# Four adjacent positions of a sequence on one partition, with the adjacency permuted to match

### Which function is being tuned?

```python
h = relu(layernorm(x))                      # x: 8 x 1024 x 128
h = relu(adj @ (h @ Wg0 + bg0))
h = relu(adj @ (h @ Wg1 + bg1))             # adj: 1024 x 1024
for p in 1..4:                              # windows of p positions
    last = lstm_last(Wih[p-1], Whh[p-1], ..., windows of p adjacent positions of h)
    h[:, arange(1024 // p) * p + p - 1] = last
x = x + h
h = relu(layernorm(x))
agg = A_hat @ h                             # A_hat: adj + I, scaled by degrees
h = relu(batchnorm(agg @ W1.T + b1))        # 256 features, moments over all 8 x 1024 rows
x = x + batchnorm(h @ W2.T + b2)            # the same
```

### Which lines change?

A partition now holds four adjacent positions of each half: position t lies in half t // 512, on partition (t % 512) // 4, in tile t % 4 of that half. A load or store of a half has then 2 KB in one piece in DRAM for each partition, where it had four pieces of 512 B. Rows and columns of the adjacency are permuted on the host in laying out the inputs, as the transpose already is. `state` is laid out by tile (four blocks of 258 columns), so that a transposed tile is still 128 adjacent columns. The copies between orders follow: `last_features` cuts its second half 172 + 336 + 4 where it was 4 + 504 + 4, and a step that keeps two runs copies them one by one.

```diff
+EACH = RUNS // TPC
+BLOCK = EACH * RUN
+def tile_order():
+    return [CH * c + TPC * p + i for c in range(NC) for i in range(TPC) for p in range(P)]
+def state_column(r):
+    return (TPC - 1 - r % TPC) * BLOCK + r // TPC
...
-        state = place("state", [P, TW])
+        state = place("state", [P, TW + EACH])
...
-        in_order = state[:, :].rearrange("p (a r) -> p r a", r=RUNS)
+        def in_order(runs):
+            at = state_column(runs[0])
+            if len(runs) == 1:
+                return state[:, at:at + EACH * (RUN - 1) + 1:EACH].unsqueeze(1)
+            if runs[1] - runs[0] == TPC:
+                return state[:, at:at + BLOCK].rearrange("p (a e) -> p e a", e=EACH)
+            apart = state_column(runs[1]) - at
+            return state[:, at:at + EACH * apart].rearrange("p (e w) -> p e w", w=apart)[:, :, 0:BLOCK:EACH]
...
-                             x[0, c * CH:(c + 1) * CH, :].rearrange("(n p) d -> p n d", p=P)).then_inc(x_first_in[c], 16)
+                             x[0, c * CH:(c + 1) * CH, :].rearrange("(p i) d -> p i d", p=P)).then_inc(x_first_in[c], 16)
...
-                sp.dma_start(xa[:, b, :, :],
-                             x[b].rearrange("(n p) d -> p n d", p=P)).then_inc(...)
+                sp.dma_start(xa[:, b, :, :].rearrange("p (c i) d -> p c i d", c=NC),
+                             x[b].rearrange("(c p i) d -> p c i d", c=NC, p=P)).then_inc(...)
...
-                    sp.dma_start(out[b, c * CH:(c + 1) * CH, :].rearrange("(n p) d -> p n d", p=P),
+                    sp.dma_start(out[b, c * CH:(c + 1) * CH, :].rearrange("(p i) d -> p i d", p=P),
                                  xa[:, b, c * TPC:(c + 1) * TPC, :]).then_inc(y_stored, 16)
...
-                if kept:
-                    by = kept[1] - kept[0] if len(kept) > 1 else 1
-                    first, last = (st.runs.index(r) for r in (kept[0], kept[-1]))
-                    act.activation(in_order[:, kept[0]:kept[-1] + 1:by, :],
-                                   st.by_run(rec)[:, first:last + 1:max(by // st.p, 1), :], ACT.Identity)
+                for runs in [kept] if len(kept) == EACH else [[r] for r in kept]:
+                    first = st.runs.index(runs[0])
+                    act.activation(in_order(runs), st.by_run(rec)[:, first:first + len(runs), :], ACT.Identity)
...
-                while t < end:
-                    a, r = divmod(t, RUNS)
-                    n = min(RUNS - r, end - t)
-                    rows = (end - t) // RUNS if n == RUNS else 1
-                    ins = act.activation(by_run[:, r:r + n, a:a + rows],
-                                         acc[c][:, t - c * CH:t - c * CH + rows * n].rearrange("p (a r) -> p r a", r=n),
-                                         ACT.Relu)
-                    t += rows * n
+                by_tile = acc[c][:, :].rearrange("p (i s) -> p i s", i=TPC)
+                whole = P // EACH
+                for first, end in [(0, EACH)] if c == 0 else [(0, 1), (1, EACH)]:
+                    a, r = divmod(c * CH + TPC * first, RUNS)
+                    n = TPC * (end - first)
+                    rows = whole + (end == 1)
+                    ins = act.activation(by_run[:, r:r + n, a:a + rows].rearrange("p (e i) a -> p e i a", i=TPC),
+                                         by_tile[:, :, 0:P:EACH].unsqueeze(1) if end == 1 else
+                                         by_tile[:, :, 0:EACH * whole].rearrange("p i (a e) -> p e i a", e=EACH)[:, first:end],
+                                         ACT.Relu)
+                first = c
+                a, r = divmod(c * CH + TPC * first, RUNS)
+                n = TPC * (2 - first)
+                ins = act.activation(by_run[:, r:r + n, a + whole].rearrange("p (e i) -> p e i", i=TPC),
+                                     by_tile[:, :, EACH * whole + first:EACH * whole + 2].rearrange("p i e -> p e i"),
+                                     ACT.Relu)
...
-                    dve.tensor_tensor(in_order[:, st.s:RUNS:st.p, :], st.by_run(gate[:, OUT, :]), st.by_run(cell_tanh),
+                    dve.tensor_tensor(in_order(st.runs), st.by_run(gate[:, OUT, :]), st.by_run(cell_tanh),
...
+            def state_tile(n):
+                at = (TPC - 1 - n % TPC) * BLOCK + n // TPC * P
+                return state[:, at:at + P]
...
-                    transposed(turn(g), c, lambda n: state[:, n * P:(n + 1) * P]).then_inc(state_t, 1)
+                    transposed(turn(g), c, state_tile).then_inc(state_t, 1)
...
+    order = tile_order()
-        x=x, adj_t=adj.T, ...
+        x=x, adj_t=adj.T[order][:, order], ...
```

More of the change, by code:

```diff
@@ L373, in _ @@
             for b in range(1, B):
-                sp.dma_start(xa[:, b, :, :],
-                             x[b].rearrange("(n p) d -> p n d", p=P)).then_inc(x_second_in if b == 1 else x_rest_in, 16)
+                sp.dma_start(xa[:, b, :, :].rearrange("p (c i) d -> p c i d", c=NC),
+                             x[b].rearrange("(c p i) d -> p c i d", c=NC, p=P)).then_inc(x_second_in if b == 1 else x_rest_in, 16)
             def stage(coming, front, lstm, ended, back, late):
@@ L499, in last_features @@
                 by_run = h2[:, :].rearrange("p (r a) -> p r a", a=RUN)
-                t, end = c * CH, (c + 1) * CH
-                while t < end:
-                    a, r = divmod(t, RUNS)
-                    n = min(RUNS - r, end - t)
-                    rows = (end - t) // RUNS if n == RUNS else 1
-                    ins = act.activation(by_run[:, r:r + n, a:a + rows],
-                                         acc[c][:, t - c * CH:t - c * CH + rows * n].rearrange("p (a r) -> p r a", r=n),
-                                         ACT.Relu)
-                    t += rows * n
+                by_tile = acc[c][:, :].rearrange("p (i s) -> p i s", i=TPC)
[7 more added lines that the diff above has]
+                                         by_tile[:, :, 0:EACH * whole].rearrange("p i (a e) -> p e i a", e=EACH)[:, first:end],
+                                         ACT.Relu)
+                first = c
[4 more added lines that the diff above has]
+                                     ACT.Relu)
                 ins.then_inc(h2_ready, 1)
@@ L1227, in gate_bias @@
         return b.reshape(MAX_SKIP * GATES, H).T
+    order = tile_order()
     laid = dict(
-        x=x, adj_t=adj.T, wg0=L0_gnn_Wg0, wg1=L0_gnn_Wg1, bg0=L0_gnn_bg0[None, :], bg1=L0_gnn_bg1[None, :],
+        x=x, adj_t=adj.T[order][:, order], wg0=L0_gnn_Wg0, wg1=L0_gnn_Wg1, bg0=L0_gnn_bg0[None, :], bg1=L0_gnn_bg1[None, :],
         wih_t=gate_weights(L0_gnn_Wih), whh_t=gate_weights(L0_gnn_Whh), bih_t=gate_bias(L0_gnn_bih),
```

### What does the profiler show before the change?

How to read it: one execution, slowest core, us unless ns; L and a number is a source line. 1 busy time by engine, 2 the same in 40 slices (tenths; PEclk the granted TensorE clock), 3 DMA queues, 4 the chain that set the end, 5 groups by cost and what they waited for, 6 DMA issues and landing times.

```text
span 712.4 us, 11719 instructions
## 1 busy us (share of the span) xinstructions
PE 672.6 (94%) x3860; PEld 585.6 (82%) x3860; DVE 511.5 (72%) x1241; ACT 325.8 (46%) x715; POOL 80.6 (11%) x64
## 2 busy tenths in 40 slices
PE   7989999799999999999999999999999999999975
PEld 7768888688898889988999899888988988978434
DVE  6867675767478766877677767877687568687675
ACT  5326345434444544543544454453544454532925
POOL 1030021022102030113002300212010002010000
PEclk9999999899999999999999999999999999999997
DMA  8730000000000100000000100010000000002308
GB/s 313 220 77 1 1 1 1 0 1 1 1 0 1 60 1 1 1 31 31 0 0 0 59 0 0 0 59 0 1 2 0 2 1 1 1 1 92 144 0 236
DMA packets 25561, 23.95 MB, mean 34 GB/s; under 512 B 2224, under 2 KB 19504, under 8 KB 25520
## 3 DMA queue, kind: packets, MB, share of 16 engines
q1 hardware_dynamic: 23360, 22.81, 9.8%
q10 hardware_dynamic: 2160, 0.61, 0.4%
HBM read 15.03 MB, written 8.39 MB: 33 GB/s over the span
## 4 chain that ended last, share of the span: by engine, by line
issue 56%; PE 24%; DVE 10%; POOL 5%; ACT 2%; DMA 1%; SPq 0%; POOLq 0%; DVEq 0%; ACTq 0%
PE bank L909 4%; PE bank L911 3%; PE bank L910 3%; PE bank L986 3%; PE bank L971 3%; PE bank L972 3%; POOL norm L347 2%; PE bank L937 2%; POOL rstd L408 2%; DMA xa<-adj_t_dram 1%; ACT cell_tanh L482 1%; DVE rec L693 1%; PE bank L964 1%; DVE cell L682 1%; ACT gate L477 1%
## 5 line engine op out<-in xcount | busy, mean ns | idle before, releaser
L477 ACT ACTIVATE gate<-bank,bias 128x258 f32<-128x258 f32 (+1 forms) x392 | 171.5, 504 | 205.9 <-PE bank L911 205.1
L909 PE MATMUL bank<-state_hi,wih_hi 128*128 128x258 f32 (+1 forms) x392 | 122.4, 312 | 8.7 <-DVE state_lo L590 5.1
L910 PE MATMUL bank<-state_lo,wih_hi 128*128 128x258 f32 (+1 forms) x392 | 118.3, 302 | 0.0
L911 PE MATMUL bank<-state_hi,wih_lo 128*128 128x258 f32 (+1 forms) x392 | 118.2, 302 | 0.0
L971 PE MATMUL bank<-adj_hi,y_hi 128*128 128x512 f32 x256 | 101.5, 397 | 0.4 <-DVE y_hi L588 0.4
L972 PE MATMUL bank<-adj_lo,y_hi 128*128 128x512 f32 x256 | 101.0, 394 | 0.0
L693 DVE TENSOR_TENSOR rec<-gate,cell_tanh 128x258 f32<-128x258 f32 (+1 forms) x104 | 56.2, 540 | 54.5 <-ACT cell_tanh L482 54.5
L909 PEld LDWEIGHTS bank<-state_hi,wih_hi 128*128 128x128 f32 x392 | 74.6, 190 | 13.9 <-DVE state_lo L590 6.0
L482 ACT ACTIVATE cell_tanh<-cell 128x258 f32<-128x258 f32 (+1 forms) x112 | 50.5, 451 | 76.6 <-DVE cell L682 55.7
L910 PEld LDWEIGHTS bank<-state_lo,wih_hi 128*128 128x128 f32 x392 | 74.9, 191 | 2.9 <-issue 0.2
L911 PEld LDWEIGHTS bank<-state_hi,wih_lo 128*128 128x128 f32 x392 | 74.6, 190 | 0.0
(11 more groups left out here) (157 smaller groups left out, 1233.7 us busy)
## 6 DMA issues: line engine op xcount, KB each, us to landing
hidden_scratch<-hb SPq DMA_DIRECT2D x16, 256.0 KB, 2.0
hidden<-hidden_scratch SPq DMA_DIRECT2D x4, 1024.0 KB, 9.0
out_dram<-xa SPq DMA_DIRECT2D x16, 256.0 KB, 3.2
xa<-adj_t_dram SPq DMA_DIRECT2D x7, 512.0 KB, 8.8
xa<-x_dram SPq DMA_DIRECT2D x7, 512.0 KB, 7.2
xa<-x_dram SPq DMA_DIRECT2D x2, 256.0 KB, 3.6
h<-adj_t_dram SPq DMA_DIRECT2D x1, 512.0 KB, 11.2
whh_first_stage<-whh_t_dram SPq DMA_DIRECT2D x2, 256.0 KB, 11.3
```

The costliest lines, as they stand in the source:

```text
L477: act.activation(gate[:, q, st.own], gate_ps[q][:, 0:n], ACT.Tanh if q == CELL else ACT.Sigmoid, bias=bias[:, (st.p - 1) * GATES + q:(st.p ...
L909: pe.matmul(bank, a_hi, b_hi, start=first, stop=False)
L910: pe.matmul(bank, a_hi, b_lo, start=False, stop=False)
L911: return pe.matmul(bank, a_lo, b_hi, start=False, stop=last)
```

### What were the times without the change?

| what | value |
|---|---|
| median of 3 runs | 714.21 us (713.06 to 714.45) |
| the profiled execution's own time | 714.32 us |
| its span in the trace | 712.4 us |
| TensorE matmul busy | 672.6 us, 94% |
| VectorE busy | 511.5 us, 72% |
| ScalarE busy | 325.8 us, 46% |
| DMA packets | 25561; under 2 KB 19504 |
| the last VectorE add (L901) | starts at 705.19 us, takes 0.69 us |
| the sixteen issues of result stores | from 695.89 us over 13.32 us |

### What was predicted before the run?

The DMA engines, not the compute engines, were taken to set the time at the kernel's end. 714.2 - 3.6 (end) - 0.4 (start), with 0 for the middle, gave 710.2 us, range 708.5 to 712.0.

### What happened to the run time?

Run time stayed within half a per cent, down by 0.32%.

The changed kernel takes 712.21 us in the median of 18 runs (710.77 to 713.45) against 714.12 us (712.56 to 716.66) of the kernel before, run beside it. The ratio is 0.9968, with a 95% interval of 0.9959 to 0.9978: 2.3 us faster (1.6 to 2.9).

A forecast was written before the change was run, and what follows sets the result against it.

The forecast's parts named there:

- The stores keep up with the adds: End of kernel: with 2 KB pieces, stores match an add each 0.70 us, 375 GB/s, below 424; 3.6 us less.
- the 2.9 allowed: After the last add: a 2.0 us store landing plus about 0.9 us of issue and closing.
- 512 B pieces are slow: Result stores at the end: 512 B pieces land in 3.2 us, hidden stores' 2 KB pieces in 2.0 us.
- The start: First graph's x load: 1.3 instead of 2.1 us at 424 GB/s, counted as 0.4 us less.
- The middle: Between start and end: nothing moves off TensorE's path; ScalarE's extra 1.6 us in all falls in idle time; counted 0.
- The rival: Each graph's hand-over: extra, smaller ScalarE instructions delay it about 0.7 us, eight times, giving 715.8 us; chance of slower 0.03.

### Why was the prediction right in direction and too large?

The prediction took 4.0 us off (710.2 us, range 708.5 to 712.0): 3.6 at the end, 0.4 at the start, 0 between. Measured were 2.3 us by the ratio. Taken off the 714.2 us from which the forecast started, that is 711.9 us, just inside the range; the median of 712.21 us itself, beside a median of 714.12 us before, lies 0.2 us above it.

**What made it faster: right.** In the kernel before the DMA engines hold the end: they store at 285 GB/s with a share of 1.04, and run on for 6.5 us after the last VectorE add. With only the stores changed to 2 KB pieces, and nothing else, the kernel took 711.43 us, a ratio of 0.9964 (0.9950 to 0.9979): 2.6 us, the whole measured gain. The time after the last add fell from 6.5 to 4.0 us. That is the main cause of the outcome: the DMA engines no longer hold the stores back at the end.

**"The stores keep up with the adds": this step failed.** It compared the rate that the adds ask for (one each 0.70 us, 375 GB/s) with what the DMA engines can carry (424 GB/s), and left out the engine that issues the stores. SyncE needs 1.51 us for a turn of its loop with two stores. Two adds come in 1.41 us at the end of the stage and in 1.20 us in its middle; the forecast took the 0.70 us of the last adds for all of them. So SyncE fell behind: the stores ran at 332 GB/s with a DMA share of 0.86, only three of the sixteen had to wait for an add, and the last was issued 1.5 us after the last add. From that issue to the end it took 2.4 us, 0.5 less than the 2.9 allowed. The end came 3.9 us after the last add where 2.9 were forecast: 2.6 us gained for 3.6. With SyncE's loop written out, the changed kernel took 710.17 us, all sixteen stores went out 0.03 us after their add, they ran at 406 GB/s, and the end came 2.6 us after the last add. In the middle of the stage the adds then asked for 437 GB/s and the DMA share was 1.03 to 1.06, so the margin of 375 under 424 was there only for the last adds.

**"512 B pieces are slow": half of the reason.** The change also moved `xa` by 32 bytes, as `state` grew, from 32 bytes below a multiple of 512 bytes onto one; the prediction did not see it. Only these 32 bytes, put into the kernel before, raised the 512 B stores from 285 to 326 GB/s, cut the time after the last add from 6.5 to 4.8 us and gave a ratio of 0.9982 (0.9968 to 0.9997). Putting the changed kernel's stores back to 512 B left 324 GB/s and 4.9 us; moving `xa` back below a boundary as well gave 285 GB/s and 6.5 us again. So the larger pieces and the shift each lift the same DMA limit far enough that SyncE's loop is the next one (1.51 us for two stores of 2 KB pieces, 1.59 us for two of 512 B), and what they bring does not add up. The Trainium skill (DMA: Bandwidth & Descriptors, section How a descriptor splits into AXI transactions) says that a piece which starts off a 256 B boundary fetches unused bytes from the boundary below. For 512 B that start 32 B below a boundary its rule makes 23 beats instead of 16; 406 GB/s x 16 / 23 = 282 GB/s is an estimate by that page of the skill, and the trace's 285 is close to it. This does not prove the rule: no run shows 512 B pieces on a boundary at 406 GB/s, since SyncE issued them for no more than 330, and the time that the packets held the 16 engines from 690 to 713 us fell only from 66.4% to 60.6% with the 32 bytes. The Trainium skill's table on the same page (section Specifications) calls 512 B enough for line rate; the 285 GB/s of the kernel before, at a DMA share of 1.04, show that the size alone did not give it here.

**The start: 0.4 us forecast, 0.7 us in the traces, for an unproven reason.** The forecast let the first graph's `x` come at 424 GB/s (0.52 MB are then 1.2 us, not quite its 1.3). It did not: from 2 to 4 us the rate rose from 248 to 272 GB/s, and the two halves landed 3.5 us after their issue instead of 3.6. Yet the first matmul of the row sums came at 44.30 instead of 45.00 us. With only the stores changed it came at 45.21, with only the 32 bytes at 44.41, with the larger loads and `xa` back below a boundary at 44.18; over all kernels with either larger loads or the shift it lies between 43.77 and 44.72 us. The runs don't part the two, and the clock differs as well: from 12 to 20 us the granted clock was 0.79 in the kernel before and in the changed one, and 1.00 in the runs of 43.77, 44.18 and 44.41 us.

**The middle: 0 forecast, a small loss, for another reason than feared.** The rival was that extra ScalarE copies would delay each graph. The copies became shorter instead (313 for 354 ns, 556 for 675 ns). A steady stage still grew from 76.69 to 76.78 us, but it did so with the 32 bytes alone (76.77 us), and not with only the stores changed (76.68 us). From the first graph's last state write (119.81 us before, 119.14 changed) to the second batchnorm's moments (690.68 and 689.97 us) the two traces take equally long (570.87 and 570.83 us), although five steady stages lost about 0.4 us. TensorE's stretches at a granted clock of 0.50 (1.2 GHz) fell differently in them: the time from the first graph's last state write to the second's was 71.68 us before and 70.33 changed, from the seventh's to the eighth's 57.99 and 58.90 us. So the traces differ by 3.3 us and the ratio gives 2.3; the microsecond between them is within the spread of single executions.

### What carries over to other kernels?

When a transfer is to keep up with a producer, compare the producer's period, the shortest that it holds for a while and not only the last, with three things: the bytes over the DMA rate, the landing time, and the issuing engine's own period, read from the starts of its issues; a DMA share under 1 with stores overdue points to the issuer, and writing its loop out is cheap. When a change alters the size of one buffer, look at where all later buffers now begin: a ratio of 0.998 can come from that alone, and it should be tested by itself before the gain is put down to the change.

### What was not expected of the hardware?

- 32 bytes in the start of a tile changed the rate of 512 B stores out of SBUF from 285 to 323 to 326 GB/s in three kernels, and moving the start back gave 285 again.
- SyncE issued two stores in 1.51 us from a loop whose waits and addresses come from registers. Written out, it issued each store 0.03 us after its add, also while the adds came 0.60 us apart; how much faster it could go was not tried.
- The start of the tiles also moved a steady stage of TensorE-bound work: 76.58, 76.69 and 76.77 us with offsets of 512, 0 and 32 bytes (the first also with the changed layout). The traces don't show why.
